# A three-stage decoder layer on eight cores: new hand-written instruction orders for the attention loop, the first head's queries rotated in PSUM by VectorE, and the exponential table loaded later

**Profile.** One profiled execution on the slowest core, in us unless ns is written; L12 is line 12 of the kernel. 1 busy time (PEld: TensorE's weight loads), 2 busy tenths in 40 slices (PEclk: granted clock), 3 DMA queues, 4 the chain that ended last, 5 costly groups with the idle time before them and its releaser, 6 DMA issues. The chain is left out here.

```text
span 264.8 us, 4447 instructions; the slowest of 8 cores (263.4 to 264.8 us)
## 1 busy us (share of the span) xinstructions
PE 241.1 (91%) x1523; PEld 210.0 (79%) x1523; DVE 202.4 (76%) x392; ACT 161.9 (61%) x336; POOL 159.6 (60%) x136
## 2 busy tenths in 40 slices
PE   7899983998999799999998989988999989999991
PEld 7798551978888688888787869856789979899991
DVE  4586663399999999999978464797637999996744
ACT  2277776397878688878776644664748561433432
POOL 4366277637779896968656718732603946977420
PEclk9999997699999999999999999999999999999997
DMA  7999444040404030303022007500433246434002
GB/s 147 268 312 313 161 82 189 10 161 11 159 16 153 4 118 4 118 5 117 0 74 85 2 10 259 221 0 0 158 135 127 88 160 227 139 130 145 0 0 79
DMA packets 10402, 29.07 MB, mean 110 GB/s; under 512 B 2534, under 2 KB 4838, under 8 KB 9100
## 3 DMA queue, kind: packets, MB, share of 16 engines
q1 hardware_dynamic: 10380, 28.79, 33.6%
HBM read 26.82 MB, written 0.52 MB: 103 GB/s over the span
## 5 line engine op out<-in xcount | busy, mean ns | idle before, releaser
L1583 POOL TENSOR_TENSOR gu_lo<-gu_raw,gu_hi 128x512 fp32r<-128x512 f32 (+1 forms) x24 | 31.7, 1346 | 5.8 <-ACT gu_hi L1572 4.6
L1044 POOL TENSOR_TENSOR wvo_lo<-wvo_raw,wvo_hi 128x1280 fp32r<-128x1280 f32 x8 | 23.5, 2943 | 14.0 <-ACT wvo_hi L688 14.0
L1705 PE MATMUL GU<-xT_hi,gu_hi 128*128 128x256 f32 x112 | 28.3, 285 | 1.0 <-issue 1.0
L699 ACT ACTIVATE X<-X,neg_max 128x512 f32<-128x512 f32 x32 | 21.1, 660 | 12.8 <-DVE neg_max L879 12.5
L1705 PE MATMUL GU<-xT_hi,gu_lo 128*128 128x256 f32 x112 | 28.0, 282 | 0.0
L888 DVE TENSOR_SCALAR probs<-X,inv 128x512 f32<-128x512 f32 x32 | 24.0, 751 | 1.1
L893 DVE TENSOR_TENSOR pT_lo<-TR,pT_hi 128x512 fp32r<-128x512 f32 x32 | 21.9, 684 | 3.6 <-ACT pT_hi L706 3.4
L457 PE MATMUL M<-pT_hi,c_hi 128*128 128x256 f32 x64 | 19.0, 297 | 5.3 <-ACT rows_raw L680 4.6
L1976 POOL TENSOR_TENSOR fh_lo<-h,fh_hi 128x256 fp32r<-128x256 f32 x12 | 10.2, 857 | 21.7 <-DVE fh_hi L1856 21.7
L1705 PEld LDWEIGHTS GU<-xT_hi,gu_hi 128*128 128x128 f32 x112 | 21.4, 191 | 2.1 <-issue 1.4
L879 DVE TENSOR_REDUCE neg_max<-X 128x1 f32<-128x512 f32 x32 | 21.8, 681 | 0.1
(11 more groups left out here) (391 smaller groups left out, 816.1 us busy)
## 6 DMA issues: line engine op xcount, KB each, us to landing
gu_raw<-in_wgu_dram SPq DMA_DIRECT2D x6, 1024.0 KB, 6.0
wvo_raw<-in_wvo_dram SPq DMA_DIRECT2D x8, 640.0 KB, 4.4
dn_raw<-in_wdn_dram SPq DMA_DIRECT2D x6, 512.0 KB, 5.8
wqk_raw<-in_wqk_dram SPq DMA_DIRECT2D x8, 320.0 KB, 7.2
stage<-in_x_dram SPq DMA_DIRECT2D x2, 512.0 KB, 10.0
stage<-in_xwkv_dram SPq DMA_DIRECT2D x1, 1024.0 KB, 8.2
spare<-in_xwkv_dram SPq DMA_DIRECT2D x1, 1024.0 KB, 10.9
stage<-in_xwq_dram SPq DMA_DIRECT2D x1, 1024.0 KB, 6.3
```

What stands on the lines that cost most here:

```text
L699: act.activation(S[t][:, :], S[t][:, :], ACT.Exp, bias=neg_max[:, n % 2, t:t + 1], scale=1.0, accum_out=total[:, n % 2, t:t + 1]).then_inc ...
L1044: pool.tensor_tensor(wvo_lo[:, j % 2, :], wvo_raw[:, j % 2, :], f32(wvo_hi[:, j % 2, :]), ALU.subtract)\
L1583: op = pool.tensor_tensor(gu_lo[:, k % 2, d, 0:width(k)], gu_raw[:, k % 2, d, 0:width(k)], f32(gu_hi[:, k % 2, d, 0:width(k)]), ALU.subtract)
L1705: mm = pe.matmul(GU[k % 2 * HT + a][:, u * NQ:(u + 1) * NQ], lhsT, rhs, start=i == 0, stop=i == len(steps) - 1)
```

**Timings so far.**

| what | value |
|---|---|
| median of 3 runs | 266.37 us (266.0 to 266.73) |
| the profiled execution's own time | 266.62 us |
| its span (core 2) | 264.8 us; the eight cores 263.4 to 264.8 |
| busy: PE, DVE, ACT, POOL | 241.1, 202.4, 161.9, 159.6 us |

**Computes.**

```python
x = layernorm(x + attention(x))            # 16 heads, latent queries (192) and keys/values (128), rotary half
x = layernorm(x + cross(x, ctx_1024))      # 16 heads of 32, 48 + 16 keys, normalised queries and keys
x = layernorm(x + experts(x))              # top 6 of 8 gates, 6 routed experts, 2 shared
...
q = rms_norm(x @ wq_a, q_a_norm_w) @ wq_b          # attention: 64 plain + 64 rotated columns a head
c, k_pe = (x @ wkv_a)[..., :128], (x @ wkv_a)[..., 128:]
kv = rms_norm(c, kv_a_norm_w) @ wkv_b
attn = softmax(q k^T / sqrt(128)); out = (attn v) @ wo
...
k = _ln(y_main @ Wk + bk); v = y_main @ Wv + bv    # cross: the projections of the context
k_dca = _ln(...); v_dca = ...; ctx = attn(q, k, v) + attn(q, k_dca, v_dca); ctx @ Wo + bo
```

**Modification.**

- **Start.** The first head's swapped halves go from ACT into the PSUM bank M, and DVE multiplies the queries with the cosines straight from their PSUM bank into the bank S[1], where they are also added up. The exponential's table is loaded after the second head's swap. The subtraction of the bias rows' means goes from DVE to POOL, `c_hi` and `ctxT` from ACT to DVE, the rounding of the third weights (`round_qk(2)`) to POOL. `q_project(1)` stands before `seed(1)`; the last two steps of `project_ctx(0)` are in period 0.
- **Values of the context.** `project_ctx(1)` leaves period 0 for the place of the 8 and 4 matmuls at the end of the attention. The cross phase takes the values straight from M into vb_hi and vb_lo, so v_wide, vmask and their operations go; two memsets of 128x1024 on POOL in period 3 come instead.
- **Loop.** `less_means` becomes two operations on POOL; the chain on k_sel moves to periods 11 to 14, and its last product to POOL; `split_vo` is made in halves; ACT's `split_q` stands behind the first softmax; `q_project(2)` before `weigh(0)`.
- **End of the attention.** The spread of the bias (bk) is one DVE operation of 128x1024 instead of four on ACT; the square root's table is loaded before it is needed.
- **Cross attention.** Both halves are opened and then ended; `scale_probs` is on POOL for both halves of the first three groups; `turn_probs(2)` stands before `output(0)`, and `output(1)` before `attend(3)`; three fill matmuls go.
- **Experts.** DVE's `split_gu_rest(3)` stands before the ranking.

```diff
-KEYS_PERIOD = 1
+KEYS_PERIOD = 12
 XWQ_PERIOD = 4
-VALUES_PERIOD = 12
+ZEROS_PERIOD = 3
...
+                    pe.wait_ge(s["q0_turned0"], 1)
...
-                    pe.wait_ge(s["kv_kept"], 2)
+                    pe.wait_ge(s["kv_kept"], 1)
+                    pe.wait_ge(s["c_split"], 2)
...
+            def project_ctx(i, steps):
+                if 0 in steps:
+                    if i == 0:
+                        pe.wait_ge(s["ctx_kept"], 2)
+                        pe.wait_ge(s["rows_kept"], 1)
+                        pe.wait_ge(s["padded"], 6)
+                        pe.wait_ge(s["small_made"], 3)
+                    pe.wait_ge(s["xwkv_loaded"], 16 * (i + 1))
+                    pe.matmul(context_bank[:, :], sel[:, QT + i, :], rows[:, :], start=True, stop=False)
+                for step in steps:
+                    g, k = divmod(step, CT)
+                    mm = pe.matmul(context_bank[:, :], ctxT[:, g, k, :], (xwk, xwv)[i][:, k, g, :], start=False,
+                                   stop=step == 2 * CT - 1)
+                if 2 * CT - 1 in steps:
+                    mm.then_inc((s["kv_done"], kept["v_done"])[i], 1)
             def turn_context_keys():
...
-                    project_ctx(1)
+                    project_ctx(0, (2, 3))
                 if n >= 2:
                     output(n - 2)
                 if n:
                     values(n - 1)
-                if n == 0:
-                    pe.wait_ge(s["c_split"], 2)
-                    weigh(0)
                 if n % 2 == 0 and n // 2 + 2 < PAIRS:
                     q_project(n // 2 + 2)
                 if n % 2 == 1 and n // 2 + 2 < PAIRS:
                     k_project(n // 2 + 2)
-                if n:
-                    weigh(n)
+                weigh(n)
...
             turn_rotated_keys()
+            q_project(1)
             seed(1)
-            project_ctx(0)
             for t in range(QT):
                 scores(0, t)
-            q_project(1)
+            project_ctx(0, (0, 1))
             for n in range(H):
...
             output(H - 1)
-            fill(LN_FILL)
+            project_ctx(1, (0, 1, 2))
...
-            fill(NEXT_FILL)
+            project_ctx(1, (3,))
...
                 keep_turned(n, 0)
+                if n == 0:
+                    split_vo(0, 0)
+                    split_vo(0, 1)
+                    keep_k(1)
                 keep_turned(n, 1)
-                if n == 0:
-                    keep_k(1)
-                if n % 2 == 0 and j - 1 < PAIRS:
-                    split_q(j - 1)
                 if n + 1 < H:
                     softmax(n + 1, 0)
                 if n == 0:
-                    split_vo(0, 0)
-                    split_vo(0, 1)
-                    keep_context(1)
-                    split_qk(3)
+                    keep_context()
                 if n:
                     keep_values(n - 1)
-                if n % 2 == 0 and 0 < j - 2:
+                if n % 2 == 0 and j - 1 < PAIRS:
+                    split_q(j - 1)
+                if n == 1:
+                    split_qk(3)
+                if n == 2:
+                    split_vo(1, 0)
+                if n % 2 == 0 and 0 < j - 2 < PAIRS - 1:
                     split_vo(j - 2, 1)
                 if n + 1 < H:
                     softmax(n + 1, 1)
+                if n == H - 2:
+                    split_vo(PAIRS - 1, 1)
...
             mean_squares(0)
-            act.wait_ge(s["centred"], 2)
+            mean_squares(1)
+            mean_squares(2)
+            act.wait_ge(s["centred"], 3)
             act.activation(rows[:, :], rows_raw[:, :], ACT.Copy).then_inc(s["rows_kept"], 1)
-            for t in range(1, TT):
-                mean_squares(t)
+            mean_squares(3)
             keep_query_latents()
             keep_key_latents()
-            act.wait_ge(s["abT_done"], 3)
-            for g, keys in enumerate((slice(0, MAIN), slice(MAIN, KEYS))):
-                act.wait_ge(s["padded"], 5)
-                act.activation(ctxT[:, g, :, :].rearrange("p k (c n) -> p k c n", c=2)[:, :, :, keys],
-                               S[1][:, 0:CT * P].rearrange("p (k c n) -> p k c n", k=CT, c=2)[:, :, :, keys],
-                               ACT.Copy).then_inc(s["ctx_kept"], 1)
             keep_first()
             swap_first(0)
-            act.activation(warm[:, 0:1], eps_a[:, 0:1], ACT.Exp)
             keep_rotated_keys(0)
             keep_k(0, (0,))
             split_first(0)
+            keep_k(0, (1,))
             swap_first(1)
+            act.activation(warm[:, 0:1], eps_a[:, 0:1], ACT.Exp)
+            keep_q(1)
+            softmax(0, 0)
             keep_rotated_keys(1)
-            keep_k(0, (1,))
-            softmax(0, 0)
             split_first(1)
             softmax(0, 1)
-            keep_q(1)
-            keep_context(0)
-            split_qk(2)
-            act.wait_ge(s["scaled"], QT + TT)
-            act.activation(c_hi[:, :, :], qc[:, :, QR:QR + KVR], ACT.Copy).then_inc(s["c_split"], 1)
             for n in range(H):
                 period(n)
             keep_context_keys()
             keep_values(H - 1)
-            keep_bias()
+            act.activation(warm[:, 0:1], eps_a[:, 0:1], ACT.Sqrt)
...
+            def turn_first():
+                dve.wait_ge(s["q_kept"], 1)
+                dve.wait_ge(s["tab_loaded"], 16)
+                dve.wait_ge(s["ctx_kept"], 2)
+                dve.tensor_tensor(first_q, QK[:, 0:NQ], tab[:, 0, 0, :], ALU.mult).then_inc(s["q0_turned0"], 1)
+                rope = slice(NOPE, NOPE + ROPE)
+                dve.wait_ge(s["q_swapped"], 32)
+                dve.tensor_tensor(q_swap[rope, 0, :], swap_bank[rope, :], tab[rope, 1, 0, :], ALU.mult)\
+                   .then_inc(s["q0_turned0"], 1)
+                dve.wait_ge(s["q0_turned0"], 2)
+                dve.tensor_tensor(first_q[rope, :], first_q[rope, :], q_swap[rope, 0, :], ALU.add)\
+                   .then_inc(s["q0_turned0"], 1)
...
+            def round_qk(j):
+                pool.wait_ge(s[f"wqk_loaded{j % 2}"], 16 * (j // 2 + 1))
+                pool.wait_ge(s["k_done"], j - 1)
+                pool.tensor_copy(wqk_hi[:, j % 2, :], wqk_raw[:, j % 2, :]).then_inc(s["wqk_hi_kept"], 1)
+            def split_vo(j, cols=slice(0, VO_W)):
+                pool.wait_ge(s["wvo_hi_kept"], 2 * (j + 1) if cols.stop == VO_W else 2 * j + 1)
+                pool.tensor_tensor(wvo_lo[:, j % 2, cols], wvo_raw[:, j % 2, cols], f32(wvo_hi[:, j % 2, cols]),
+                                   ALU.subtract).then_inc(s["wvo_lo_kept"], 1)
+            def less_means(heads, before):
+                means = mean[0:heads.shape[0], 0:XH]
+                pool.wait_ge(s["centred"], before + 1)
+                pool.tensor_scalar(means, means, -1.0 / HD, None, ALU.mult).then_inc(s["centred"], 1)
+                pool.wait_ge(s["centred"], before + 2)
+                pool.tensor_tensor(heads, heads, means.unsqueeze(2).to_broadcast(list(heads.shape)), ALU.add)\
+                    .then_inc(s["centred"], 1)
...
-                scale_probs(dve, d, 0, "first_scaled")
+                if d == DT - 1:
+                    scale_probs(dve, d, 0).then_inc(s["first_scaled"], 1)
...
-                scale_probs(pool, d, 1, "last_scaled")
+                if d < DT - 1:
+                    scale_probs(pool, d, 0)
+                scale_probs(pool, d, 1).then_inc(s["last_scaled"], 1)
...
+            turn_probs(2)
             output(0)
-            turn_probs(2)
-            output(1)
             turn_probs(3)
             attend(2)
+            output(1)
             attend(3)
...
+            experts["split_gu_rest"](dve, 3)
...
-                if k and k + 2 < N_EXP:
+                if k > 1 and k + 2 < N_EXP:
```

More of the change, by code:

```diff
@@ L260, in rest_of_first @@
             engine.wait_ge(s[f"q0_turned{e}"], 3)
-            engine.tensor_tensor(q_lo[:, 0, e, :], q_rot[:, e, :], f32(q_hi[:, 0, e, :]), ALU.subtract)\
+            engine.tensor_tensor(q_lo[:, 0, e, :], q_rot[:, e, :] if e else first_q, f32(q_hi[:, 0, e, :]),
+                                 ALU.subtract)\
                 .then_inc(s[f"q0_lo{e}"], 1)
@@ L657, in split_first @@
                 act.wait_ge(s[f"q0_turned{e}"], 3)
[L658 removed]
+                act.activation(q_hi[:, 0, e, :], q_rot[:, e, :] if e else first_q, ACT.Copy).then_inc(s["q0_hi"], 1)
             def split_q(j):
```

319 lines of the change are left out of this document (158 added, 161 removed).

**After the run.**

| | median | runs |
|---|---|---|
| before | 266.11 us (265.83 to 266.73) | 10 |
| after | 256.15 us (255.37 to 257.83) | 10 |

The account below looks back on a forecast made before the run. PE was taken to bound the kernel, with DVE close behind. The terms -0.3 - 8.4 - 4.8 - 0.3 - 0.7 + 0.2 = -14.3 took 266.62 to 252.3 us, stated as 252.5, range 248.8 to 258.5.

Parts of the forecast that it names:

- two signs of being wrong: Clock below 1.00 in a window after 33 us, or PE's waits in the loop naming POOL's q_lo.
- Part 1, the start: Start: table load leaves the path to the first scores, POOL's means delay the latents; -0.3 us, bounds -1.0 and +0.8.
- the +1.05 for POOL's two operations: Start: POOL's means operations end at 20.6, delaying ACT's rows, the latents and all behind them by about 1.05 us.
- Part 2, period 0: Period 0: values' projection and ACT's copy leave, the gap and slow clock go; -8.4 us, bounds -9.2 and -5.5.
- my check: Period 0 by pieces: projection 3.3, gap 4.56, clock 2.1 us, less 1.2 of new short waits.
- Part 3, the loop: Attention loop from period 1: DVE relieved, k_sel chain and POOL's power moved late; -4.8 us, bounds -6.0 and -1.0.
- Part 4: End of attention: values' projection replaces fill, table load earlier, DVE's bias spread eats most; -0.3 us, bounds -0.8 and +0.6.
- part 6: Experts: PE's wait for the split moves to gate_up(4), ranking is later; +0.2 us, bounds -1.0 and +0.6.
- Part 5, cross attention: Cross attention: first scores about 0.8 us earlier, DVE loses scalings, new copies take part back; -0.7 us, bounds -1.8 and +0.8.
- the start keeps POOL late: Rival, period 0: q_rot 2 us later, PE idles 2 to 3 us, clock falls; 256 us, chance 0.14.
- The loop stays with its handshakes: Rival, loop: excess comes from the maximum-to-pT_lo chain and stays, part 3 only -1.8; 255.3 us, chance 0.13.
- become the bound: Rival, loop: POOL, filled to 11.3 of 12.7 us per pair, becomes the bound, slower; 268 us, chance 0.04.

Follow-up runs that it names:

- means_on_dve: Against both_late, the four subtractions of the means in periods 5 to 11 are on DVE again: 257.78 us, ratio 0.966 to the kernel before.
- table_back: Against both_late, the exponential's table is loaded where it was before the change, ahead of k_hi: 254.13 us, ratio 0.9537 to the kernel before.
- copy_and_keys_early: Kernel before, with ACT's values copy ahead of split_q(1) and DVE's split_k(1) ahead of normalise(1,0): 262.4 us, ratio 0.985.
- both_late: Changed kernel, with xwv issued behind pair 4's weights and xwq behind load_vo(2): 252.03 us, ratio 0.9487 to the kernel before.
- less_late: Against both_late, split_vo(1,0) in period 1, make_small in period 14, hidden(2) ahead of accumulations and split_dn(2): 252.85 us, ratio 0.9471 to the kernel before.
- scale_on_dve: Against both_late, DVE again scales the first half of every cross-attention group: 257.16 us, ratio 0.9643 to the kernel before.

**Why the prediction was right, and where it was not.**

The direction, the size and the range held: 256.15 in 248.8 to 258.5. The point was 3.6 too low, and the place is periods 1 to 3. One of the two signs of being wrong that the prediction names did show: a clock below 1.00 after 33 us, 0.76 in period 2 of core 6. With both transfers moved the time, 252.0 to 252.4, meets the point, but that is in part luck: there the start, period 0 and the cross attention gave 0.5, 0.3 and 0.5 us more than forecast, and periods 1 to 3 gave 1.3 less.

- **What bounds the kernel**: right. The gap of period 0 and the slow clock behind it were the largest item, and DVE's load a further one; means_on_dve shows the latter.
- **Part 1, the start** (-0.3): mis-sized. The step that failed is the +1.05 for POOL's two operations ahead of `rows`: they ended at 19.15 and not at 20.6, since POOL came to them 1.3 us earlier than in the old rows; `rows` ran at 19.18, and the last squares at 19.73, 0.5 before their old time. The first scores start 1.0 earlier (28.81, 27.80, medians of the cores) where I said 0.3. Period 0 starts 0.96 earlier in the median of the cores (33.28, 32.32), not 0.4. The load's way off the path counted for 0.4 to 0.8 (table_back), less than my 1.5: the changed kernel's ACT waits 0.58 us for the keys' transposes at that place, which the load would fill. Both errors point opposite ways. The drain that the Trainium skill (ScalarE: Activation LUTs, What ACT_TABLE_LOAD costs) adds is not in the row: load at 28.50, the next instruction at 29.80. Nor does table_back, with 0.4 to 0.8 in all, leave room for it.
- **Part 2, period 0** (-8.4): right, and 0.2 to 0.3 better. Period 0 is 7.59 instead of 16.22. As forecast: no wait over 1 us, clock 1.00, `q_project(2)` as cover. The pieces of my check come out near as well: copy_and_keys_early takes 5.8 us from the gap and the clock by order alone, where they were 4.56 and 2.1 less 1.2 of new waits, and 2.8 are left where I had 3.3.
- **Part 3, the loop** (-4.8): this is the step that was wrong, and its periods 1 to 3 are the place. From period 4 on it gave -3.2 where I said -3.0. In periods 1 to 3 I said -1.8, from period 1 (-0.8) and period 2 (-1.0), and nothing for period 3. Undisturbed (both_late) they give -0.5: -0.5, -1.0, and +1.0 because period 3 grew from 6.12 to 7.10 us. So part 3 is -3.7 there, 1.1 short. In the changed kernel periods 1 to 3 are 5.2 longer on the slowest core, and part 3 is +2.0. I named the xwv load in no term: I followed every instruction of the five engines' lists, and SP's only for the swaps. The transfer that moved from the start to behind xwq was in the diff, its size (1 MB, 10.9 us to landing at its old place) in the page of the profile. Following each queue that a step is moved past would have found it.
- **Part 4** (-0.3) -0.2, **part 6** (+0.2) +0.16 on the cores shown and +0.07 in the medians: right. For part 6 the place is the one given, the wait of 1.4 us for gu_lo at `gate_up(4)`, and the moved split took 1.22 us instead of 0.68, near the 1.3 that I had. Behind the wait stands DVE: POOL began that gu_lo at 212.51, after 5.26 us of waiting for fh_hi, and less_late, which moves DVE's `hidden(2)`, has no such wait.
- **Part 5, cross attention** (-0.7): -1.25. The scores are the smaller piece (DVE's wait for them went from 2.4 to 2.3 us, its first maximum came 0.45 earlier against the phase's start and not 0.8); what I had as a side effect, DVE's relief, is worth 1.5 (core 2 of scale_on_dve).
- **The rivals**: "the start keeps POOL late" did not happen; the waits of PE in the loop never name q_lo in the changed kernel, so POOL did not become the bound either. "The loop stays with its handshakes" gives about the right time (255.3) for a wrong reason: it had the loop from period 4 on unchanged, where 3.2 us went. No rival named the transfers.

**What to carry to other kernels.**

When work is moved out of the way in a kernel whose order is written by hand, move its transfer's place with the same care: list what stands behind it in the issuing queue and who reads that first. One more megabyte made everything behind it 2.8 to 3.0 us later here, small copies too, and on the engine that does not get its data the whole list stands still. And an engine that is at 92 to 94% of the time (DVE here, 63.75 of 69.27 us after and 85.4 of 90.8 before) passes most of what is put on it to the path: 4.9 us of it cost 3.8. Before a difference is laid to an edit, look whether the granted clock fell in stretches that the edit does not touch.
